# A causal linear attention kernel: scores only within squares of 64 tokens, key-value state carried every 64 tokens

## The edit

The scores are made only for the four squares of 64 by 64 tokens on the diagonal of a task. All earlier squares reach a query through the state, which is now kept per 64 tokens: `SF` gains an axis of two (EARLY, WHOLE), and a second copy of the padded values (EARLY) holds only the half of a chunk that comes first in time, with zeros in the rest, so that one product gives both the early and the whole key-value sums. The products of masked scores and values become twice as many, of 64 rows and 64 columns, in two turns; those of the state become twice as many, of 64 columns. The mask runs twice a task in place of four times. `own_sums` takes the key-value sums out of PSUM with one product by the head parity, and `add_state` adds them in SBUF. The two calls of `scores` become one. The order of steps on PE, ACT, DVE and POOL and the table of banks are new, in the steady part and in the end; three small tiles now lie in memory that the weights of finished layers held.

```diff
-STEADY = [("AVM", 1, (4, 5)), ("HT", 2, (6,)), ("KT", 0, (7,)), ("SC0", 0, (0, 1, 2, 3)), ("XD", 3, (6,)),
+STEADY = [("AVM", 1, (4, 5)), ("HT", 2, (6,)), ("KT", 0, (7,)), ("SC", 0, (0, 1, 2, 3)), ("XD", 3, (6,)),
...
-                def scores(t, f):
...
-                    for g in range(4):
-                        if g % 2 == 0:
-                            claim(pe, step, t, slice(g, g + 2))
-                        product(g, first, 0, slice(0, 2), 1, first)
-                        product(g, second, 1, slice(0, 2), 0, second)
-                    for g in range(4):
-                        product(g, first, 1, slice(0, 1), 0, first)
-                        ins = product(g, second, 0, slice(1, 2), 2, second)
+                def scores(t):
...
+                    for f in range(2):
                         for s in range(CPT):
+                            for g in range(4):
+                                rg = slice(32 * g, 32 * g + 32)
+                                for h in range(2):
+                                    at, to = CH * s + HALF * h, CH * (2 * f + s)
+                                    ins = nc.tensor.matmul(P[HALF * h:HALF * h + HALF, g, to:to + CH],
+                                                           PK[rg, buf, f, at:at + HALF],
+                                                           QE[rg, buf, 4 * f + 2 * s + h].rearrange("p a i -> p (a i)"),
+                                                           start=True, stop=True, skip_group_check=True)
...
-                                    ins = nc.tensor.matmul(attn_bank(f)[to:to + 32, CH * s:CH * s + CH],
-                                                           VP[:, buf, s, 8 * f + 2 * g + par, :], SM[:, f, g, 1 - s, :, par, :],
-                                                           start=(s == 0 and par == 0), stop=False, skip_group_check=True)
+                def attend_squares(t, turn):
...
+                    for s in range(CPT):
+                        for par in range(2):
+                            for g in range(4):
+                                for h in range(2):
+                                    f, rows_ = (h + turn) % 2, slice(HALF * h, HALF * h + HALF)
+                                    to, at = 32 * ((g + f) % 4), CH * s + HALF * h
+                                    ins = nc.tensor.matmul(attn_bank(f)[to:to + 32, at:at + HALF],
+                                                           VP[rows_, WHOLE, buf, s, 8 * f + 2 * g + par, :],
+                                                           SM[rows_, buf, g, f, s, par, :],
+                                                           start=(turn == 0 and s == 0 and par == 0), stop=False,
+                                                           skip_group_check=True)
+                    ins.then_inc(chunks_done if turn else turned, 1)
...
-                    for s in range(CPT):
-                        if s == 0 and opens:
+                    for s, h, before in ((0, 0, (1 - buf, 1, 1)), (0, 1, (buf, 0, 0)), (1, 1, (buf, 0, 1)), (1, 0, (buf, 1, 0))):
...
-                                state = SF[rg, buf, 0, f, :] if s else SF[rg, 1 - buf, 1, f, :]
-                                ins = nc.tensor.matmul(attn_bank(f)[to:to + 32, CH * s:CH * s + CH], state,
-                                                       PQ[rg, buf, f, CH * s:CH * s + CH], start=False, stop=True,
+                                ins = nc.tensor.matmul(attn_bank(f)[to:to + 32, at:at + HALF],
+                                                       SF[rg, before[0], before[1], before[2], f, :],
+                                                       PQ[rg, buf, f, at:at + HALF], start=False, stop=True,
                                                        skip_group_check=True)
...
-                                ins = nc.tensor.matmul(kv[32 * g:32 * g + 32, f, :],
+                                ins = nc.tensor.matmul(key_sums(t)[32 * g:32 * g + 32, s, :, f, :],
                                                        KTK[:, t % 2, s, f, 32 * g:32 * g + 32], v_pair(t % 2, s, f, g),
...
-                def mask(t, f, pair):
+                def mask(t, pair):
...
+                    nc.vector.tensor_tensor(SM[:, t % 2, own].rearrange("p g f s a i -> p g (f s a) i"),
+                                            P[:, own, :].rearrange("p g (n i) -> p g n i", i=HALF),
+                                            MASK[:, :].unsqueeze(1).unsqueeze(1).to_broadcast([128, 2, 4 * CPT, HALF]),
+                                            ALU.mult).then_inc(scores_masked, 1)
...
+                def own_sums(t):
...
+                    nc.vector.tensor_tensor(KVS[:, :, :, :, :].rearrange("p s k f c -> p (s k f) c"),
+                                            key_sums(t).rearrange("p s k f c -> p (s k f) c"),
+                                            PARS[:, :, :].rearrange("p a c -> p (a c)").unsqueeze(1)
+                                            .to_broadcast([128, 4 * CPT, 32]), ALU.mult) \
...
+                    if s == 0 and t % NBLK == 0:
+                        ins = nc.vector.tensor_copy(to, own)
+                    else:
+                        ins = nc.vector.tensor_tensor(to, own, start.rearrange("p f c -> p (f c)").unsqueeze(1)
+                                                      .to_broadcast([128, 2, 64]), ALU.add)
...
+                    for s in range(CPT):
+                        rows_, chunk = slice(HALF * s, HALF * s + HALF), slice(s, s + 1)
+                        nc.vector.tensor_tensor(to(EARLY, rows_, chunk), *product(rows_, chunk), ALU.add)
+                    every = slice(0, 128), slice(0, CPT)
+                    nc.vector.tensor_tensor(to(WHOLE, *every), *product(*every), ALU.add) \
...
                 def layers(it):
...
                     if full_task(it - 1):
-                        attend_chunks(it - 1)
+                        attend_squares(it - 1, 0)
...
                     if any_task(it):
                         keys_by_token(it)
                     if full_task(it - 1):
+                        attend_squares(it - 1, 1)
                         attend_state(it - 1)
```

More of the change, by code:

```diff
@@ L53 @@
[L53 to L62, removed]
@@ L157 @@
 NCOL = at
-IDENTITY, CAUSAL = 3, 8
-ALL_CONSTS = CAUSAL + 2 * CPT * 2
+IDENTITY, CAUSAL = 3, 6
+ALL_CONSTS = CAUSAL + 2 + 2 * CPT
+EARLY, WHOLE = 0, 1
 ROWS = ("bv", "bv", "bo", "g1", "be1", "bf2", "g2", "be2")
@@ L226, in sandwich @@
         KTK = sb("phi_k_tok", [128, 2, CPT, 2, 128])
-        VP = sb("v_padded", [128, 2, CPT, HEADS, 32])
-        SM = sb("scores_masked", [128, 2, 4, CPT, 2, 2, HALF])
-        SF = sb("state", [128, 2, CPT, 2, 32])
+        VP = sb("v_padded", [128, 2, 2, CPT, HEADS, 32])
+        SM = sb("scores_masked", [128, 2, 4, 2, CPT, 2, HALF])
+        SF = sb("state", [128, 2, CPT, 2, 2, 32])
         OS = sb("attn_num_den", [128, 2, CPT, CH])
@@ L275, in sandwich @@
         GF = QS[:, 0]
+        LBT, WR, WM = (WA[:, l, 0:2 * D].rearrange("p (n d) -> p n d", n=2) for l in range(3))
         P = ctx.enter_context(nc.psum_tensor("banks", [128, 8, 512], F32))
@@ L399, in released @@
         def released(eng, bank, held):
-            if held is not None and held[0] in ("SC0", "SC1"):
-                eng.wait_ge(scores_masked, 4 * nth(held[1]) - (3 if held[0] == "SC0" else 1) + bank // 2)
+            if held is not None and held[0] == "SC":
+                eng.wait_ge(scores_masked, 2 * nth(held[1]) - 1 + bank // 2)
             elif held is not None and held[0] == "AVM":
@@ L425, in column, with v_pair, key_sums @@
             return COL[:, COLUMNS[name] + n:COLUMNS[name] + n + 1]
-        def v_pair(buf, s, t, g):
-            heads = VP[:, buf, s, HT_ * t:HT_ * t + HT_, :].rearrange("p (a b) (q c) -> p a (b q) c", b=2, c=SLOT)
-            return heads[:, g, 0::3, :]
+        def v_pair(buf, s, f, g):
+            heads = VP[:, :, buf, s, HT_ * f:HT_ * f + HT_, :].rearrange("p k (a b) (q c) -> p k a (b q) c", b=2, c=SLOT)
+            return heads[:, :, g, 0::3, :]
+        def key_sums(t):
+            return half("KV", t).rearrange("p (s k f c) -> p s k f c", s=CPT, f=2, k=2)
         with nc.Block() as block:
@@ L506, in attend_chunks, with warm_behind_tables @@
[L506 to L524 removed]
+                def warm_behind_tables(n):
+                    pe.wait_ge(col_ready, 1)
+                    keep_warm(n, WARM_LATER)
@@ new lines, in scores @@
+                def scores(t):
+                    buf = t % 2
+                    claim(pe, "SC", t)
+                    logits_read(pe, t, False)
+                    logits_read(pe, t, True)
+                    for f in range(2):
+                        for s in range(CPT):
+                            for g in range(4):
[6 more added lines that the diff above has]
+                                                           start=True, stop=True, skip_group_check=True)
```

(130 more changed lines are left out.)

416 lines of the change are left out of this document (197 added, 219 removed).

## The computation

```python
kv = jnp.einsum('bhclm,bhcld->bhcmd', Kc, Vc)          # chunks of 128 tokens
ksum = Kc.sum(axis=3)
kv_pre = jnp.cumsum(kv, axis=2) - kv
ks_pre = jnp.cumsum(ksum, axis=2) - ksum
scores = jnp.einsum('bhcim,bhcjm->bhcij', Qc, Kc)
scores = jnp.where(mask, scores, 0.0)                   # lower triangle
num = jnp.einsum('bhcij,bhcjd->bhcid', scores, Vc) + jnp.einsum('bhcim,bhcmd->bhcid', Qc, kv_pre)
den = scores.sum(-1) + jnp.einsum('bhcim,bhcm->bhci', Qc, ks_pre)
out = num / (den[..., None] + ATT_EPS)
```

## Baseline

| what | us |
|---|---|
| median of three executions | 338.87 |
| the three executions | 338.68 to 340.51 |
| span of the execution that was profiled (slowest core) | 337.4 |
| the same span on the fastest core | 333.4 |
| PE busy | 319.4 (95%) |
| PE weight loads busy (they overlap the matmuls) | 269.1 (80%) |
| DVE busy | 244.4 (72%) |
| ACT busy | 215.7 (64%) |
| POOL busy | 155.0 (46%) |

### Profiler output for the unedited kernel

The page is one execution under the profiler, slowest core; times in us unless marked ns, Lnnn a source line. Parts: engine busy times, 40 slices in busy tenths (PEclk is TensorE's granted clock), DMA queues, the critical chain, the costliest instruction groups (busy, mean ns, idle before and its releaser), DMA issues.

```text
span 337.4 us, 15259 instructions; the slowest of 8 cores (333.4 to 337.4 us)
## 1 busy us (share of the span) xinstructions
PE 319.4 (95%) x6409; PEld 269.1 (80%) x6409; DVE 244.4 (72%) x565; ACT 215.7 (64%) x463; POOL 155.0 (46%) x233
## 2 busy tenths in 40 slices
PE   8978999999999999999999999999999997899993
PEld 7866888788888888888888888888878775668873
DVE  4577678678778778878678878778759557666865
ACT  2535867767876876876776876776864693535340
POOL 3511547525636624735533744543737253035432
PEclk9999999999999999999999999999999999999998
DMA  7202200110200020100120100021700000000000
GB/s 121 103 2 96 67 3 4 33 53 16 67 4 2 33 66 5 65 4 2 35 65 4 65 4 16 22 65 17 208 6 4 0 3 2 4 2 2 1 3 31
DMA packets 4631, 11.00 MB, mean 33 GB/s; under 512 B 652, under 2 KB 2004, under 8 KB 4564
## 3 DMA queue, kind: packets, MB, share of 16 engines
q1 hardware_dynamic: 4032, 9.66, 9.4%
q10 hardware_dynamic: 532, 0.37, 0.9%
HBM read 9.76 MB, written 0.26 MB: 30 GB/s over the span
## 4 chain that ended last, share of the span: by engine, by line
PE 84%; DVE 5%; issue 5%; ACT 4%; POOL 2%; POOLq 0%; DVEq 0%; ACTq 0%
PE banks L520 11%; PE banks L669 11%; PE banks L491 11%; PE banks L591 7%; PE banks L606 7%; PE banks L599 6%; PE banks L649 6%; PE banks L540 4%; PE banks L624 3%; PE banks L568 3%; PE banks L615 3%; PE banks L656 3%; PE banks L556 2%; PE banks L475 2%; PE banks L573 2%
## 5 line engine op out<-in xcount | busy, mean ns | idle before, releaser
L1382 DVE TENSOR_TENSOR scores_masked<-banks,causal 128x1024 f32<-128x1024 f32 x88 | 103.8, 1219 | 24.2 <-PE banks L491 22.4
L1782 POOL TENSOR_TENSOR ln_rstd<-ln_var_eps,minus_half 128x2 f32<-128x2 f32 x22 | 15.5, 705 | 74.7 <-DVE ln_var_eps L1402 74.3
L520 PE MATMUL banks<-scores_masked,v_padded 128*32 128x128 f32 x1408 | 45.3, 274 | 1.6 <-issue 1.2
L669 PE MATMUL banks<-w_ffn,ff_feat 128*128 128x128 f32 x352 | 43.8, 276 | 0.4 <-ACT ff_feat L1138 0.4
L491 PE MATMUL banks<-phi_q_by_parity,phi_k 32*64 32x256 f32 (+1 forms) x1408 | 42.3, 334 | 1.4 <-DVE scores_masked L1382 0.5
L1056 ACT ACTIVATE lines_squares<-banks,b_qk 128x256 f32<-128x256 f32 x92 | 36.1, 474 | 10.4 <-PE banks L573 10.4
L669 PEld LDWEIGHTS banks<-w_ffn,ff_feat 128*128 128x128 f32 x352 | 41.3, 192 | 1.2 <-issue 0.6
L520 PEld LDWEIGHTS banks<-scores_masked,v_padded 128*32 128x32 f32 x1408 | 38.2, 110 | 3.1 <-issue 3.1
L1138 ACT ACTIVATE ff_feat<-banks,tables_by_feature 128x256 f32<-128x256 f32 x88 | 36.7, 479 | 5.5 <-PE banks L656 4.0
L491 PEld LDWEIGHTS banks<-phi_q_by_parity,phi_k 32*64 32x64 f32 x1408 | 27.7, 131 | 12.6 <-issue 4.4
L1073 ACT ACTIVATE phi_q<-banks 128x512 f32<-128x512 f32 x22 | 13.2, 598 | 35.9 <-PE banks L591 35.9
(11 more groups left out here) (155 smaller groups left out, 734.2 us busy)
## 6 DMA issues: line engine op xcount, KB each, us to landing
w_ffn<-packed_w_ffn SPq DMA_DIRECT2D x6, 512.0 KB, 4.0
layer_rows<-packed_layer_rows SPq DMA_DIRECT2D x5, 512.0 KB, 3.7
w_attn<-packed_w_attn SPq DMA_DIRECT2D x5, 256.0 KB, 2.6
x_in_tok<-x SPq DMA_DIRECT2D x4, 128.0 KB, 5.9
q_int<-packed_q_int SPq DMA_DIRECT2D x1, 384.0 KB, 5.4
lora_a<-packed_lora_a SPq DMA_DIRECT2D x1, 384.0 KB, 7.6
q_bias_rows<-packed_q_bias SPq DMA_DIRECT2D x1, 384.0 KB, 9.2
layer_rows<-packed_layer_rows SPq DMA_DIRECT2D x1, 320.0 KB, 8.0
```

The costliest lines, as they stand in the source:

```text
L520: ins = nc.tensor.matmul(attn_bank(f)[to:to + 32, CH * s:CH * s + CH], VP[:, buf, s, 8 * f + 2 * g + par, :], SM[:, f, g, 1 - s, :, par, : ...
L669: ins = nc.tensor.matmul(chunks("W2", t)[:, s, :], Y[:, t % 2, f, CH * s:CH * s + CH], WD[:, l, f, :], start=(first and s == 0 and f == ti ...
L1382: nc.vector.tensor_tensor(SM[:, f, 2 * pair:2 * pair + 2].rearrange("p g s h a i -> p g s (h a i)"), by_chunk_, MASK[:, :, :, :, :].rearra ...
```

## Expected

PE was taken to bound the kernel with hardly any idle time; its small products would fall from 4.87 to 4.2 us a task, 14 us over 22 tasks, plus 1 us at the end, giving 324 us (range 311 to 340).

## On the chip

New time over old: 1.103, so slower.

| | before | after |
|---|---|---|
| median, us | 338.89 | 374.49 |
| executions, us | 338.68 to 340.51 | 372.01 to 376.76 |
| span of the profiled execution, us | 337.4 | 375.0 |
| PE busy, us | 319.4 | 321.1 |
| PE idle (span less busy), us | 18.0 | 53.9 |

The kernel became slower: ratio 1.103, 95% interval 1.097 to 1.109. PE's busy time hardly moved, so nearly all of the 37.6 us by which the span grew is new idle time on PE (35.9 us). Times and ratios here leave out three executions of two later kernels in which the cores of one die were slowed.

The account below looks back on a forecast made before the run.

Parts of the forecast that it names:

- four kinds of small products: On PE, per full task before: score-value products 2.05 us, scores 1.84, state 0.70, key-value sums 0.28; their total sets the time.
- The interval between short products: On PE, score-value products after: 128 records a task, between 9 and 19 ns each, taken as 13 ns, 1.7 us.
- The terms of the sum: PE's four small-product groups per task: 4.2 us after against 4.87 before, 0.65 us less, times 22 gives 14 us.
- The way to the other side: PE records cost at least 22 ns whatever the columns: 1.2 us more a task, about 364 us; chance of slower 0.17.
- the 1 us that I had forecast for the end: At the kernel's end, where PE's slices fall, shorter steps, with DVE losing two 1.22 us masks a task, save another 1 us.

## Review

### Why the prediction was wrong

I had forecast 324 us, with a range of 311 to 340, from the sum of PE's work; the kernel took 374.5 us.

- *"So the time follows what PE spends on four kinds of small products in each of 22 full tasks."* This is the step that failed; it left no room for PE waiting for its own instructions. PE's busy time stayed (319.4 to 321.1 us) and its idle time rose from 18.0 to 53.9 us; 33.0 us of that, against 1.6 us before, is time in which PE waited for the next block of 256 instructions. 32 of these 33 stalls begin at the same place in a block, and all end 2.3 to 3.1 us after a 16384-byte packet has started on the queue that brings the instructions. The change made two groups twice as many instructions and put them close together: 188 matmul records in 3.39 us, then a stall of about a microsecond, in nearly every task. This is the main cause of the measured outcome. It is shown from both sides: with the score-value products replaced by long products that take more of PE's time (49.0 us for 38.7) in fewer records (6051 in place of 8515), all else of the change kept, the kernel took 342.5 us, with 4.7 us of stalls; and the kernel before, with nothing changed but each score-value product split into two, took 381.0 us, with 29.6 us of the same stalls.
- *The interval between short products.* I had read from 32 key-value records that short products can follow one another every 9 ns, and had taken 13 ns for the score-value products. The number was right for the records themselves. But 32 matmul records with their weight loads are 64 instructions, a quarter of a block; what a stretch of some 290 records waits for at the boundaries of its blocks, they don't show. A row of the kernel before should have warned: the 64 score-value records of one iteration were cut into 34 and 30 with 0.54 us of "issue" between, at no place where the program waits. The second part (start, duration, group, idle before it):

```profile
160.52 1.07 PE L520 MATMUL banks<-scores_masked,v_padded 128*32 128x128 f32 x30 [0.54 <-issue]
```

The same kind of stall was there before the change, at 1.6 us in the whole kernel; 4 of its 5 pieces begin at the same place in a block.

- *The terms of the sum.* I had taken per task 1.7 us for score-value products, 1.2 for scores, 0.85 for the state and 0.45 for the key-value sums, 4.2 in all. Measured were 1.74, 1.29, 1.11 and 0.66, 4.8 us in all (some scores at low clock). The state and the key-value sums were sized too low. For the kernel before I had added up 4.87, with 0.28 for the key-value sums by the distance to the start of the next group; by their busy time they took 0.46, and the sum is 5.05. Over the whole trace the four groups went from 112.7 us to 105.5, 7 us less where I had forecast 14.
- *The clock.* I had not thought of it. Some stalls were followed by stretches at a granted clock of 0.50, the 1.2 GHz level, 22.6 us within the span of the slowest core against 1.9. PE was busy for 20.2 us of them, so they cost about 10 us (an estimate: half of that). Without them PE's busy time would have fallen by some 8 us, by the same estimate. With all score-value products replaced by long ones the low clock shrank with the stalls, to 7.4 us; but the kernel before with its products split had 10.6 us of it with 29.6 us of stalls, so the two do not go in step.
- *The way to the other side.* I had named a fixed floor of 22 ns for each record, giving 364 us. The sign and nearly the size came out so, but by luck: that floor would have shown as busy time, and the score-value records ran at 13.6 ns (12.3 us / 904) between the stalls.
- *DVE.* Its busy time fell from 244.4 to 213.7 us as expected, and no gain from it shows, as PE was the engine that bound the kernel. No run isolates the 1 us that I had forecast for the end.

What stays open: whether an order of steps exists that spreads the same instructions widely enough. Moving the scores behind the next values gave 382.8 to 385.7 us, as the stall stayed and the feed-forward products began to wait for ACT. And filling the stall with other work failed: 1 us of long products in front of the state products of each task cost 21 to 22 us in the changed kernel, where part of the stalls moved on to the scores, and 18.5 us in the kernel before, which has hardly any stalls. Open, too, is why the next block does not start to come earlier.

### What to carry to other kernels

Count instructions, not only columns: each matmul record here has a weight load beside it, so 128 of them are a block of 256 instructions. If 128 matmul records in a row take less than about 3.4 us on PE (the smallest distance between two blocks on the slowest core here), look for idle time that ends with "issue" inside a group, at a place where the program has no wait. To test it, count PE's records up to each stall: here nearly all counts left the same remainder when divided by 256. Splitting a product into two of half the size is not free even where PE's busy time says so; a change that cuts work but raises the instruction count in a dense stretch should be costed by blocks of 256 instructions too. Where such cuts are already in the profile, however small, as the 1.6 us here, take them as a warning.

### What the runs showed that was not expected

- On the slowest cores of the eight kernels, 139 of 146 PE stalls for instructions begin at the same place in a block of 256 records. A stall ended 2.2 to 3.1 us after the start of a packet on the instruction queue in 141 of the 145 stalls that have one before them (the other four took 3.4 to 5.9 us); packets started at least 3.2 us apart on every core of every run.
- 64 records of float32 products of 64 rows by 32 columns, 64 columns moving, follow one another in 0.79 us (152.78 to 153.57), 12 ns a record, 6 ns an instruction. With 128 rows the same columns took 53.1 us / 2816 = 19 ns a record in the kernel before with its products split, against 38.7 / 2816 = 14 ns with 64 rows in the changed kernel.
- 8 records added to a task of the changed kernel moved block boundaries from one group into another (idle time in the state products from 18.2 to 6.5 us, in the scores from 3.6 to 11.2), so where stalls fall can depend on small additions elsewhere.
